# Moving the turned x1 transfers from SyncE's queue to ScalarE's in an eight-core attention layer

### What is the reference?

```python
q, k, v = split_heads(x @ wq + bq), split_heads(x @ wk + bk), split_heads(x @ wv + bv)   # 8 heads of 48
scores = jnp.einsum('bhqd,bhkd->bhqk', q, k) * scaling + adj[:, None, :, :]
ctx = jnp.einsum('bhij,bhjd->bhid', jax.nn.softmax(scores, axis=-1), v)
x1 = rmsnorm(x + ctx @ wo + bo, alpha1, gamma1)
ff = silu(x1 @ w1 + b1) @ w2 + b2                     # 384 -> 1536 -> 384
x2 = rmsnorm(x1 + ff, alpha2, gamma2)
return layernorm(x + x2, axis=-1)
```

### Which lines change?

ScalarE issues the 24 moves of turned x1 (`cross_x1`, 4 for each of 6 tiles) in a DMA queue of its own, at places in its own list; the waits ahead of them are the same. SyncE's list puts the first rows, the first adjacency and the identity ahead of the first heads' moves, and `x_gamma2.0` ahead of the last heads' moves. The lists of all five engines are new, and so are TensorE's banks. What the steps compute is unchanged. The lists of VectorE and GpSimd are cut here.

```diff
--- before.py
+++ after.py
@@ -32,58 +32,57 @@
 
 
 SYNC_ORDER = """
-    xT.1:0 wo.0:1 rows.0:0 heads.0:0-1 ident.0:0 adj.0:0 xT.2:0 wo.0:2 rows.0:1 x1.0:0 w1.0:2 heads.1:0-1 wo.0:0
-    adj.1:0 w2.0:1 ctx.0:0-1 xT.3:0 w1.0:0 rows.0:2 ctx.0:2-3 w2.0:0 adj.2:0 heads.2:0-1 w2.0:2 ctx.1:0-1 w1.0:1
-    rows.0:3 heads.3:0-1 x1.1:0 cross.2:0 ctx.1:2-3 x1_cross.1:0 x_gamma2.0:0 ctx.2:0 cross.2:1 ctx.2:1 adj.3:0
-    x1_cross.1:1 ctx.2:2-3 x1.2:0 cross.3:0 x1_cross.2:0-1 out.0:0-1 x_gamma2.1:0 ctx.3:0-1 cross.3:1 x1.3:0 ctx.3:2-3
-    x1_cross.3:0-1 out.1:0-1 x_gamma2.2:0 x_gamma2.3:0 out.2:0-1 out.3:0-1
+    xT.1:0 rows.0:0 adj.0:0 ident.0:0 heads.0:0-1 wo.0:2 xT.2:0 wo.0:1 rows.0:1 x1.0:0 w1.0:2 heads.1:0-1 wo.0:0
+    adj.1:0 w2.0:1 ctx.0:0-1 rows.0:2 w1.0:0 xT.3:0 heads.2:0 ctx.0:2-3 heads.2:1 adj.2:0 w2.0:0 w2.0:2 w1.0:1
+    ctx.1:0-1 rows.0:3 x_gamma2.0:0 heads.3:0 x1.1:0 ctx.1:2-3 cross.2:0 heads.3:1 cross.2:1 adj.3:0 ctx.2:0-3 x1.2:0
+    cross.3:0 x_gamma2.1:0 ctx.3:0-1 out.0:0-1 cross.3:1 x1.3:0 ctx.3:2-3 x_gamma2.2:0 out.1:0-1 x_gamma2.3:0 out.2:0-1
+    out.3:0-1
 """
 TENSOR_ORDER = """
-    v.0:0-1@6,7 qk.1:0-1@0,1 scores.0:0-1@2,3,4,5 qk.1:2-5@6,0,2,3 qk.2:0@7 probsT.0:0@1,6 qk.2:1-4@0,2,3,4
-    context.0:0@7 scores.1:0@5,1 probsT.0:1@0,6 scores.1:1@2,3 qk.2:5@7 v.1:0@4 attention_out.0:0@5 context.0:1@1
-    probsT.1:0@0,6 v.1:1@7 v.2:0-1@4,1 context.1:0@0 attention_out.0:1@2 qk.3:0-3@7,6,3,5 probsT.1:1@0,2
-    scores.2:0-1@7,6,3,0 x1T.0:0@2 context.1:1@7 x1T.0:1@6 qk.3:4-5@5,2 attention_out.1:0@4 v.3:0-1@5,2
-    up.0:0-11@6,1,7,6,1,7,6,1,7,6,4,1 attention_out.1:1@7 context.2:0@3 down.0:0@6 down.0:1-5 down.0:6@0 down.0:7-9
-    scores.3:0-1@4,1,3,7 context.2:1@6 attention_out.2:0@4 down.0:10-11 up.1:0-7@1,5,2,0,6,1,5,2 attention_out.2:1@0
-    up.1:8-11@6,1,5,4 down.1:0@2 down.1:1-2 context.3:0@6 down.1:3-5 down.1:6@1 down.1:7-11 up.2:0-5@0,3,5,4,7,6
-    attention_out.3:0@2 context.3:1@0 up.2:6-10@3,1,5,4,7 attention_out.3:1@6 down.2:0@0 up.2:11@3 down.2:1-5
-    down.2:6@1 down.2:7-11 up.3:0-11@5,4,7,2,6,3,5,4,0,1,7,2 down.3:0@6 down.3:1-5 down.3:6@3 down.3:7-11
+    v.0:0-1@6,7 qk.1:0-1@0,1 scores.0:0-1@2,3,4,5 qk.1:2-5@6,7,0,2 qk.2:0@1 probsT.0:0@3,6 qk.2:1-3@7,0,2 context.0:0@1
+    scores.1:0-1@3,4,5,7 probsT.0:1@6,0 qk.2:4-5@1,6 v.1:0@3 attention_out.0:0@2 context.0:1@4 probsT.1:0@1,0 v.1:1@6
+    v.2:0-1@4,3 context.1:0@5 attention_out.0:1@7 scores.2:0@1,0 probsT.1:1@6,2 qk.3:0-5@5,6,7,1,0,5 scores.2:1@6,7
+    x1T.0:0-1@1,0 context.1:1@5 v.3:0@2 attention_out.1:0@1 up.0:0-10@0,4,3,5,0,4,3,5,0,4,3 attention_out.1:1@5
+    up.0:11@0 context.2:0@4 scores.3:0@3,1 down.0:0@0 down.0:1-5 down.0:6@6 v.3:1@5 down.0:7-11 context.2:1@7
+    attention_out.2:0@0 up.1:0-6@4,3,1,6,2,7,4 attention_out.2:1@3 up.1:7-10@1,6,2,7 down.1:0@5 up.1:11@0 down.1:1
+    scores.3:1@4,1 context.3:0@6 down.1:2-5 down.1:6@3 down.1:7-11 attention_out.3:0@2 up.2:0-7@7,0,4,1,6,5,3,7
+    context.3:1@0 up.2:8-11@4,1,6,5 down.2:0@3 attention_out.3:1@7 down.2:1-5 down.2:6@0 down.2:7-11 up.3:0-3@4,1,2,6
+    down.3:0@5 up.3:4-11@7,4,3,1,2,6,7,0 down.3:1-5 down.3:6@4 down.3:7-11
 """
 SCALAR_ORDER = """
-    qk.0:0-5 qk.1:0 exp.0:0-3 qk.1:1-2 w_hi.0:2 qk.1:3-4 w_hi.0:1 qk.1:5 qk.2:0 probsT.0:0 qk.2:1 exp.0:4-7 ctxT_hi.0:0
-    qk.2:2-4 w_hi.0:5 probsT.0:1 exp.1:0-3 qk.2:5 ctxT_hi.0:1 probsT.1:0 w_hi.0:3 exp.1:4-6 squares1.0:0 ctxT_hi.1:0
-    exp.1:7 squares1.0:1 qk.3:0-2 w_hi.0:6 probsT.1:1 x1T_hi.0:0 qk.3:3 x1T_hi.0:1 w_hi.0:8 qk.3:4-5 w_hi.0:4 exp.2:0-1
-    ctxT_hi.1:1 exp.2:2-3 silu.0:0-6 squares1.1:0 silu.0:7-11 exp.2:4-6 ctxT_hi.2:0 exp.2:7 squares1.1:1 squares2.0:0
-    x1T_hi.1:0-1 exp.3:0-1 ctxT_hi.2:1 squares2.0:1 exp.3:2-3 silu.1:0-6 squares1.2:0 silu.1:7-9 squares1.2:1
-    silu.1:10-11 exp.3:4-6 ctxT_hi.3:0 exp.3:7 x1T_hi.2:0-1 squares2.1:0 silu.2:0-1 squares2.1:1 silu.2:2-5 ctxT_hi.3:1
-    silu.2:6-10 squares1.3:0-1 silu.2:11 x1T_hi.3:0-1 silu.3:0-1 squares2.2:0-1 silu.3:2-11 table.3:0 last_hi.3:1
-    squares2.3:0 root3.3:0 squares2.3:1 root3.3:1
+    qk.0:0-5 w_hi.0:2 qk.1:0-1 exp.0:0-3 w_hi.0:1 qk.1:2-5 qk.2:0 probsT.0:0 qk.2:1 exp.0:4-7 qk.2:2 ctxT_hi.0:0
+    w_hi.0:5 probsT.0:1 qk.2:3-4 exp.1:0-3 qk.2:5 ctxT_hi.0:1 w_hi.0:3 probsT.1:0 exp.1:4-6 squares1.0:0 exp.1:7
+    ctxT_hi.1:0 probsT.1:1 squares1.0:1 w_hi.0:6 qk.3:0-2 w_hi.0:8 qk.3:3-5 x1T_hi.0:0-1 w_hi.0:4 exp.2:0-1 ctxT_hi.1:1
+    exp.2:2-3 silu.0:0-10 squares1.1:0 silu.0:11 squares1.1:1 exp.2:4-7 x1_cross.1:0 ctxT_hi.2:0 squares2.0:0
+    x1_cross.1:1 x1T_hi.1:0-1 squares2.0:1 ctxT_hi.2:1 exp.3:0-3 silu.1:0-5 squares1.2:0 silu.1:6-8 squares1.2:1
+    silu.1:9-11 x1_cross.2:0-1 ctxT_hi.3:0 exp.3:4-5 x1T_hi.2:0-1 exp.3:6-7 squares2.1:0-1 silu.2:0-7 ctxT_hi.3:1
+    silu.2:8-9 squares1.3:0 silu.2:10-11 squares1.3:1 x1_cross.3:0-1 x1T_hi.3:0-1 silu.3:0 squares2.2:0 silu.3:1-4
+    squares2.2:1 silu.3:5-11 last_hi.3:1 table.3:0 squares2.3:0 root3.3:0 squares2.3:1 root3.3:1
 """
 ...
@@ -475,18 +474,6 @@
                 for i in range(QUARTERS):
                     sp.dma_start(probsT[:, i, :, :], probs[i * size : (i + 1) * size, :, :]).then_inc(crossed.sem, 16)
 
-            def cross_x1(g, t):
-
-                sp.wait_ge(x1_turned.sem, x1_turned.at(g - 1, t + 1))
-                if g == 1:
-                    sp.wait_ge(xT_split.sem, xT_split.at(G - 2, 1))
-                else:
-                    sp.wait_ge(x1T_split.sem, x1T_split.at(g - 1, t + 1))
-                size = P // QUARTERS
-                quarters = crossed_x1(t).rearrange("p (i n) -> p i n", i=QUARTERS)
-                for i in range(QUARTERS):
-                    sp.dma_start(quarters[:, i, :], x1_quarters(t)[i * size : (i + 1) * size, :]).then_inc(x1_crossed[t].sem, 16)
-
             def load_ident(_, n):
                 sp.dma_start(ident[:, :], ident_d).then_inc(ident_in.sem, 16)
 
@@ -529,7 +516,7 @@
                 sp.dma_start(stage[:, k, 2 * D : 3 * D], watt_d[k * P : (k + 1) * P, 2 * D : 3 * D]).then_inc(v_in[k].sem, 16)
             steps = {
                 "ident": load_ident, "rows": load_rows, "wo": load_wo, "w1": load_w1, "w2": load_w2, "xT": load_xT, "adj": load_adj,
-                "x1": load_x1, "x_gamma2": load_x_gamma2, "heads": move_heads, "ctx": move_context, "cross": cross_probs, "x1_cross": cross_x1, "out": store,
+                "x1": load_x1, "x_gamma2": load_x_gamma2, "heads": move_heads, "ctx": move_context, "cross": cross_probs, "out": store,
             }
             for name, g, n, _ in in_order(SYNC_ORDER):
                 steps[name](g, n)
@@ -812,6 +799,18 @@
                     act.wait_ge(v_done.sem, v_done.at(1, TILES))
                 nc.scalar.copy(x1T_tile(x1T_hi, t), x1T_source(g, t)).then_inc(x1T_hi_done.sem, 1)
 
+            def cross_x1(g, t):
+
+                act.wait_ge(x1_turned.sem, x1_turned.at(g - 1, t + 1))
+                if g == 1:
+                    act.wait_ge(xT_split.sem, xT_split.at(G - 2, 1))
+                else:
+                    act.wait_ge(x1T_split.sem, x1T_split.at(g - 1, t + 1))
+                size = P // QUARTERS
+                quarters = crossed_x1(t).rearrange("p (i n) -> p i n", i=QUARTERS)
+                for i in range(QUARTERS):
+                    act.dma_start(quarters[:, i, :], x1_quarters(t)[i * size : (i + 1) * size, :]).then_inc(x1_crossed[t].sem, 16)
+
             def silu(g, f):
 
                 act.wait_ge(up_done.sem, up_done.at(g, f + 1))
@@ -880,7 +879,7 @@
 
             steps = {
                 "w_hi": split_next_hi, "qk": evacuate_qk, "exp": exponentials, "probsT": evacuate_probsT,
-                "ctxT_hi": context_hi, "squares1": squares1, "x1T_hi": x1T_high, "silu": silu, "squares2": squares2, "root3": last_root3,
+                "ctxT_hi": context_hi, "squares1": squares1, "x1_cross": cross_x1, "x1T_hi": x1T_high, "silu": silu, "squares2": squares2, "root3": last_root3,
                 "last_hi": last_residual_hi, "table": load_root_table,
             }
             for name, g, n, _ in in_order(SCALAR_ORDER):
```

More of the change, by code:

```diff
@@ L61 @@
+    silu.2:8-9 squares1.3:0 silu.2:10-11 squares1.3:1 x1_cross.3:0-1 x1T_hi.3:0-1 silu.3:0 squares2.2:0 silu.3:1-4
+    squares2.2:1 silu.3:5-11 last_hi.3:1 table.3:0 squares2.3:0 root3.3:0 squares2.3:1 root3.3:1
 """
 VECTOR_ORDER = """
-    xT_split.1:0 v.0:0 add_adj.0:0-1 max.0:0-1 v.0:1 xT_split.2:0 norm.0:0-1 w_lo.0:2 add_adj.0:2-3 max.0:2 probsT.0:0
-    max.0:3 norm.0:2-3 w_hi.0:0 ctxT_lo.0:0 add_adj.1:0-1 max.1:0-1 probsT.0:1 w_lo.0:5 norm.1:0-1 residual1.0:0 v.1:0
-    ctxT_lo.0:1 w_hi.0:7 add_adj.1:2 v.1:1 probsT.1:0 add_adj.1:3 max.1:2-3 xT_split.3:0 w_lo.0:3 residual1.0:1
@@ L66 @@
[L66 to L75, removed]
@@ L76 @@
-    hidden_hi.2:11 hidden_lo.2:9-10 out.1:1 x1.3:1 turn_x1.3:1 x1T_lo.3:0-1 y2.2:0-1 hidden_hi.3:0-2 z.2:0-1
-    hidden_hi.3:3-5 out.2:0 hidden_hi.3:6-10 hidden_lo.3:8 last.3:1 hidden_lo.3:9 hidden_hi.3:11 hidden_lo.3:10 y2.3:0
-    z.3:0 out.2:1 out.3:0 y2.3:1 z.3:1 out.3:1
```

(23 more changed lines are left out.)

### What did one profiled run look like?

One profiled execution on the slowest core, in us unless ns is written; L12 is line 12 of the kernel. 1 busy time (PEld: TensorE's weight loads), 2 busy tenths in 40 slices (PEclk: granted clock), 3 DMA queues, 4 the chain that ended last, 5 costly groups with the idle time before them and its releaser, 6 DMA issues.

```text
span 192.7 us, 3816 instructions; the slowest of 8 cores (189.8 to 192.7 us)
## 1 busy us (share of the span) xinstructions
PE 182.9 (95%) x1400; PEld 177.3 (92%) x1400; DVE 142.4 (74%) x282; ACT 98.4 (51%) x280; POOL 69.3 (36%) x80
## 2 busy tenths in 40 slices
PE   6999989999999999999979999999999999999970
PEld 6999979899998999999969999999999999999960
DVE  0384199699999995998498989987658918848534
ACT  3254079984784994592119845745244103545120
POOL 2000005202530055930631488104896203796300
PEclk9999999999999999999999999999999999999998
DMA  4774793777778307016520340274030134021021
GB/s 81 237 223 95 139 290 79 153 178 282 205 210 244 83 3 184 30 23 123 126 54 5 104 109 0 65 178 135 3 102 0 41 82 126 14 75 41 0 82 41
DMA packets 15891, 20.45 MB, mean 106 GB/s; under 512 B 4992, under 2 KB 13696, under 8 KB 15872
## 3 DMA queue, kind: packets, MB, share of 16 engines
q1 hardware_dynamic: 15872, 20.20, 40.1%
HBM read 13.77 MB, written 1.57 MB: 80 GB/s over the span
## 4 chain that ended last, share of the span: by engine, by line
PE 67%; DVE 12%; DMA 8%; issue 4%; POOL 3%; ACT 2%; SPq 2%; POOLq 0%; DVEq 0%
PE psum L547 55%; PE psum L596 4%; PE psum L670 3%; DVE w_lo L916 3%; DMA x_gamma<-x_in 2%; DMA adj<-adj_in 2%; DVE probs L954 2%; PE psum L654 2%; DMA x<-x_in 2%; DMA stage<-watt_in 2%; PE psum L644 2%; DVE neg_max L962 1%; SPq L488 1%; ACT qkT L769 1%; PE psum L579 1%
## 5 line engine op out<-in xcount | busy, mean ns | idle before, releaser
L547 PE MATMUL psum<-x1T_hi,w_hi 128*128 128x256 f32 x162 | 45.4, 280 | 0.0
L547 PE MATMUL psum<-x1T_hi,w_lo 128*128 128x256 f32 x162 | 45.3, 279 | 0.0
L547 PE MATMUL psum<-x1T_lo,w_hi 128*128 128x256 f32 x162 | 45.2, 279 | 0.0
L823 ACT ACTIVATE hT<-psum,cols 128x256 f32<-128x256 f32 x48 | 22.1, 475 | 23.4 <-PE psum L547 19.9
L547 PE MATMUL psum<-w_hi,hT_hi 128*128 128x384 f32 x96 | 32.7, 341 | 0.0
L547 PE MATMUL psum<-w_lo,hT_hi 128*128 128x384 f32 x96 | 32.5, 339 | 0.0
L547 PE MATMUL psum<-w_hi,hT_lo 128*128 128x384 f32 x96 | 32.5, 339 | 0.0
L1163 POOL TENSOR_TENSOR hT_lo<-hT,hT_hi 128x256 fp32r<-128x256 f32 x36 | 28.0, 796 | 9.6 <-DVE hT_hi L1036 9.6
L547 PEld LDWEIGHTS psum<-x1T_hi,w_hi 128*128 128x128 f32 x162 | 30.4, 188 | 0.4 <-issue 0.2
L547 PEld LDWEIGHTS psum<-x1T_hi,w_lo 128*128 128x128 f32 x162 | 30.4, 188 | 0.0
L547 PEld LDWEIGHTS psum<-x1T_lo,w_hi 128*128 128x128 f32 x162 | 30.4, 188 | 0.0
(11 more groups left out here) (115 smaller groups left out, 382.5 us busy)
## 6 DMA issues: line engine op xcount, KB each, us to landing
stage<-w_in SPq DMA_DIRECT2D x6, 768.0 KB, 7.1
probsT<-probs SPq DMA_DIRECT2D x16, 128.0 KB, 2.8
stage<-watt_in SPq DMA_DIRECT2D x8, 192.0 KB, 5.8
x<-x_in SPq DMA_DIRECT2D x4, 384.0 KB, 3.8
x_gamma<-x_in SPq DMA_DIRECT2D x4, 384.0 KB, 4.3
out<-y SPq DMA_DIRECT2D x8, 192.0 KB, 2.1
xT<-xT_in SPq DMA_DIRECT2D x3, 384.0 KB, 6.0
xT<-qkT SPq DMA_DIRECT2D x24, 48.0 KB, 2.0
```

The lines of the kernel that those rows point to most:

```text
L547: done = nc.tensor.matmul(out, left[a](step), right[b](step), start=first and n == 0 and m == 0, stop=last and n == len(steps) - 1 and m == 2,
L823: nc.scalar.activation(hT[:, f % RING, :], bank("up", g, f)[:, 0:NT], ACT.Silu, bias=col("b1", f)).then_inc(hT_done.sem, 1)
```

### What were the times without the change?

| | before |
|---|---|
| time, median of 3 runs | 194.65 us (193.56 to 197.12) |
| time of the profiled execution | 194.46 us |
| its span, slowest core (5) | 192.7 us |
| spans of all cores | 189.8 to 192.7 us |
| granted TensorE clock, all cores | 0.990 to 0.998 |
| busy TensorE, VectorE, ScalarE, GpSimd | 182.9, 142.4, 98.4, 69.3 us |

### What did the forecast say?

TensorE was taken to bound the kernel, 182.90 us busy in a 192.7 us span. 194.65 - 0.9 - 1.1 = 192.65 us at best, with half a microsecond allowed for new waits: likeliest 193.2 us, range 191.4 to 196.0 us.

### What happened to the run time?

Change in run time: -0.55%.

| | before | after |
|---|---|---|
| time, median of 22 runs each | 194.59 us | 193.41 us |
| ratio after / before | | 0.9945, 95% interval 0.9923 to 0.9967 |
| profiled execution, its time | 194.46 us | 192.09 us |
| its span, slowest core | 192.7 us (core 5) | 190.3 us (core 3) |
| spans of all cores | 189.8 to 192.7 us | 189.4 to 190.3 us |

The account below looks back on a forecast made before the run.

Parts of the forecast that it names:

- the first wait: TensorE's 0.9 us wait for the split of the third group's xT, ending at 28.05; adjacency issued earlier covers it.
- the second wait: TensorE's 1.1 us wait for an adjacency sum near 98; x_gamma2 ahead of four turned-x1 issues should remove it.
- 0.5 us of new waits: Allowance of half a microsecond for waits of the new order that still reach TensorE.
- The term of the two waits: Both TensorE waits closed, 0.9 and 1.1 us, taking 194.65 to 192.65 us at best.
- 14.1 us of issues: 24 turned-x1 issues of 588 ns added to ScalarE's order, which had waited 18.8 us for these moves.
- strongest way to a slower kernel: ScalarE stands at unfinished x1 turns, TensorE lacks banks: 1.5 us in three groups, 199 us; over 2% slower: 0.06.

### Why was the prediction right, and which of its terms were not?

**The main cause.** The kernel is faster because two waits of TensorE, the engine that bounds it, are closed: 0.66 us near 27 us (for the split of the third group's xT) and 0.44 us near 97 us (for an adjacency sum that frees a bank), means over the eight cores. The first goes back to the first adjacency, which stood in SyncE's list behind the heads' moves and was issued at 19.25 us; the second to x_gamma2, which stood behind four moves of turned x1. Putting the adjacency and the identity first, with everything else as before, closed the first wait on all cores, at a ratio of 0.9966. Putting x_gamma2 ahead as well, still with all moves on SyncE, gave 0.9941, where the whole change gave 0.9945. The intervals of these two runs overlap (0.9943 to 0.9989, 0.9917 to 0.9966); that the second place adds to the first is shown by the traces: from the first product of `v.0`, the first step of TensorE's list, to the last matmul TensorE took 170.64 us before, 169.94 us with the first place changed and 169.03 us with both. So the two places in one list are enough for the gain; ScalarE's queue and the new lists add nothing that was measured on top.

**The first wait.** The prediction said that an adjacency issued before the heads' moves lands before the scores end, and that this closes the wait. It did: with the adjacency ahead the sum waits for the scores and no longer for the load (on core 6 it starts at 20.05 us and not at 23.17, 1.9 us earlier if counted from the first product of `v.0`), and the wait is gone on all eight cores, as it is with x_gamma2 ahead too. In the three kernels with the old lists and the adjacency at its old place it stands on seven, three and seven cores. The prediction put that saving at about a microsecond, as it had the sum begin after the scores of both tiles; it begins after those of the first. TensorE won 1.13 us there in the mean, where the prediction had 0.9.

**The second wait.** The prediction said that the four issues of turned x1 ahead of x_gamma2 delay a chain by way of GpSimd. That was right: with the load ahead, add_gamma2 ran at 83.7 us and not at 91.5, and the mean wait fell to 0.12 us. What the prediction did not have is that the waits are coupled. With the adjacency alone put first, TensorE arrives earlier at a chain that hasn't moved, and the second wait grew from 0.44 to 0.72 us (one execution each).

**The size.** The prediction took both waits from the slowest core, 0.9 + 1.1 = 2.0 us, and put 0.5 us of new waits against them, 193.2 us. The time measured was 1.07 us lower (ratio 0.9945), and the time from the first product of `v.0` to the last matmul fell by 1.19 us. The term of the two waits was too large: with only the two places in SyncE's list changed that time fell by 1.61 us and not by 2.0. It is the second wait that was mis-sized; 1.1 us is its length on the slowest core, and the mean of the eight is 0.44 us, with none on the two quickest. The 0.5 us of new waits was about right: the whole change takes 0.42 us longer from `v.0` to the last matmul than the two places alone (169.45, 169.03 us), and its timelines show 0.27 us of new waits (0.75 and 0.46 us on one core, 0.14 to 0.51 on three others). That 193.2 us comes within 0.2 us of the 193.41 measured is in part luck, as the gain was forecast at 1.45 us, and the median of the unchanged kernel was 193.21 to 194.59 us in three sets of runs.

**ScalarE's issues.** The prediction counted 14.1 us of issues as nearly free, because ScalarE waits for these very moves anyway. In the full change that held: a block of eight, put at 4.7 us, takes 6.0 us in group 2 and 5.1 us in group 3, and no wait of TensorE comes of it. As the strongest way to a slower kernel it named ScalarE standing at a turn of x1 that isn't done until TensorE runs out of free banks, at 1.5 us in each of three groups. A slower kernel was found, but by another way. With the lists of before and the moves put on ScalarE at like places the kernel took 198.29 us against 193.21: of 6.6 us that ScalarE stands on core 4, 5.9 us are the eight issues themselves and 0.7 us the turn. The block stands in front of the exponentials of the last group's second tile, VectorE waits for those ahead of x1T_lo, and TensorE waits for x1T_lo, not for a bank, 2.9 to 3.5 us on every core. It was one pause in one group, with a half clock behind it on six cores. In the full change VectorE's list has x1T_lo ahead of what waits for those exponentials, which is the likely reason that the block does no harm there; no run changed that order alone. With that one block back on SyncE the ratio was 1.0008.

**What the queue is worth.** It depends on the lists. With the new lists and the moves back on SyncE, ahead of the context moves, the kernel took 193.64 us against 193.21 (ratio 1.0018, interval 0.9996 to 1.0040, clear of that of the whole change, 0.9923 to 0.9967), with a wait of 0.83 us for the context move. With them behind the first two context moves the ratio was 0.9970, with x1 late; its interval, 0.9944 to 0.9996, overlaps that of the whole change. In the new lists both are needed at about 92 us, and a second issuer serves both. With the old lists SyncE alone reached 0.9941. The Trainium skill, "DMA: Bandwidth & Descriptors", section "Issuing engines are not separate DMA queues", says that DMAs started by several engines share the same 16 engines and that only the time to issue them is saved. The runs agree: from issue to landing the moves took 2.0 us at the median when SyncE issued them and 2.4 us when ScalarE did, so a second queue made none of them faster, and what was won is the 2.5 us of issue in front of another move.

### What carries over to other kernels?

Read a wait that bounds a kernel on every core before it goes into a sum: the slowest core had 2.0 us of what was 1.1 us in the mean, and closing one wait fed the next. To size a gain of half a per cent, time the same product in both traces, in the mean of all cores. Where an in-order issuer holds up a load that nothing blocks, first try its place in the list, which takes no compute engine's time. Moving DMA issues to a compute engine puts 0.6 us for each in that engine's order, and eight in a row ahead of the wrong step cost 2.65% here.

### What did the runs show of the hardware that was not expected?

With the lists of before and ScalarE as the issuer, a pause of TensorE of 2.9 to 3.5 us brought the granted clock down to 0.50 on six of eight cores. When it fell differs. On cores 0, 2 and 7 it was down by the end of the pause, and matmuls of 256 columns started every 0.213 us from the first ones on. On cores 3, 4 and 6 it fell 0.8 to 1.5 us after work had started again: on core 4 they started every 0.117 us, then every 0.213 us, then every 0.117 us again. It stayed down for 3.4 us on five of the six, and for 6.8 us on core 0, where it fell 0.7 us before the end of the pause (at 129.3 us):

```profile
128.70:129.30 0.60, 0.00 (x0) 0.50 0.63 206
129.30:135.30 6.00, 6.00 (x28) 0.50 0.42 91
135.50:138.00 2.50, 2.50 (x23) 1.00 0.00 0
```

These are the two levels of 2.4 and 1.2 GHz, and the Trainium skill, "TensorE: Matmul & The Clock Gate", section "Part 1: The HAM clock gate", names the same two. On cores 1 and 5, with pauses of 2.98 and 3.11 us, the clock stayed at 1.00. So like pauses cost nothing more on two cores, some 1.5 us more on five others (16 matmuls at 0.213 us on core 4) and 2.7 us more on core 0 (28 of them). In the profiled executions of the other kernels, with pauses of up to 1.4 us behind the start, the mean granted clock of every core was 0.989 or more.

The idle time that the profile gives leaves out the first 0.17 us or so of a pause: with turned x1 crossed late on SyncE a matmul on core 0 starts 0.42 us after the one before it, 0.25 us later than its usual 0.17, and its timeline shows no idle time there. For the wait near 27 us, which seven cores have, this makes some 0.15 us in the mean (an estimate); what else lies between its 0.66 us of idle time and the 1.13 us that closing it won wasn't traced.
